# Array shape of the expert passes, masks and filler behind a recurrence on TensorE

## What was changed

`whole=True` becomes the default of `tiled`. Only the steps and the projections of x pass False. The projection of a slot is issued ahead of the expert passes instead of behind them. The filler of 768 columns becomes 640; that of 512, 192, 64 and 256 columns stays.

```diff
 def fill_behind(c, s):
     if c == 0:
-        return 512 if s in S_XP0 else 768
+        return 512 if s in S_XP0 else 640
     if s < S_MM:
-        return 512 if s in (S_MASK, S_MASK + 1) else 768
+        return 512 if s in (S_MASK, S_MASK + 1) else 640
     if s in S_XP:
         return 64 if c < LAST else 256
     return 192
...
-            def tiled(out, weights, moving, made, whole=False, **flags):
+            def tiled(out, weights, moving, made, whole=True, **flags):
...
-                tiled(pre[:, q, own], Wx_sb, x_of(c)[:, own], None, start=(i == 0), stop=True, skip_group_check=True)
+                tiled(pre[:, q, own], Wx_sb, x_of(c)[:, own], None, False, start=(i == 0), stop=True,
+                      skip_group_check=True)
...
-                tiled(sum_of(t, q, s), Wh_sb, last, summed, start=False, stop=True, skip_group_check=True)
-
-            def keep_busy(bank, left, whole=False):
+                tiled(sum_of(t, q, s), Wh_sb, last, summed, False, start=False, stop=True,
+                      skip_group_check=True)
+
+            def keep_busy(bank, left):
                 while left > 0:
                     n = min(left, 2 * D)
-                    tiled(bank[:, 2 * N:2 * N + n], ones[:, 0:128], ones[:, 0:n], None, whole, start=True, stop=True)
+                    tiled(bank[:, 2 * N:2 * N + n], ones[:, 0:128], ones[:, 0:n], None, start=True, stop=True)
                     left -= n
...
                     tiled(z[:, k % 2, 0:N], W1_pair[:, part % 2, own], (hm_hi, hm_lo)[part // 2][:, e, :], None,
-                          c == LAST, start=(e == 0 and part == 0), stop=False)
+                          start=(e == 0 and part == 0), stop=False)
...
                 for s in range(C):
                     step(c * C + s, q, s)
-                    ffn_slot(c - 1, 1 - q, s)
                     if c + 1 < NCH and s in S_XP:
                         project_x(c + 1, 1 - q, S_XP.index(s))
+                    ffn_slot(c - 1, 1 - q, s)
                     keep_busy(spare, fill_behind(c, s))
```

More of the change, by code:

```diff
@@ L484, in ffn_pass @@
                             pe.wait_ge(onehotT_ready, c + 1)
-                        tiled(z[:, k % 2, 0:N], b_part[:, k * 128:(k + 1) * 128], onehotT[:, :], z_made, c == LAST,
+                        tiled(z[:, k % 2, 0:N], b_part[:, k * 128:(k + 1) * 128], onehotT[:, :], z_made,
                               start=False, stop=True)
                     else:
-                        tiled(y[:, 0:N], b_part[:, H:H + D], onehotT[:, :], y_made, c == LAST, start=False, stop=True)
+                        tiled(y[:, 0:N], b_part[:, H:H + D], onehotT[:, :], y_made, start=False, stop=True)
                 elif layer == 0:
@@ L512, in ffn_pass @@
                     tiled(y[:, 0:N], W2_pair[:, part % 2, own], (gm_hi, gm_lo)[part // 2][:, k, e, :], None,
-                          c == LAST, start=(k == 0 and e == 0 and part == 0), stop=False)
+                          start=(k == 0 and e == 0 and part == 0), stop=False)
             def ffn_slot(c, q, s):
@@ L530, in ffn_slot @@
                             tiled(mask_of(half)[:, e, :], own.to_broadcast([128, 128]), ident16[:, 0:N],
-                                  mask_made if e == HALF - 1 else None, c == LAST, start=True, stop=True)
+                                  mask_made if e == HALF - 1 else None, start=True, stop=True)
                         if c == LAST:
@@ L536, in ffn_slot @@
                                 tiled(last_mask_copy(half)[:, e, :], own.to_broadcast([128, 128]), ident16[:, 0:N],
-                                      mask_copy_made if e == HALF - 1 else None, True, start=True, stop=True)
+                                      mask_copy_made if e == HALF - 1 else None, start=True, stop=True)
                 if s == S_MASK + 2:
                     tiled(z[:, 1, 128:128 + N], onehot[:, :, :].rearrange("p i e -> p (i e)"), ident16[:, 0:N],
-                          onehotT_made, c == LAST, start=True, stop=True)
+                          onehotT_made, start=True, stop=True)
                 for layer, k, e, part in passes_behind(s):
@@ L546, in ffn_slot @@
                     ffn_pass(c, layer, k, e, part)
-            keep_busy(spare, FILL_FIRST, True)
+            keep_busy(spare, FILL_FIRST)
             pe.wait_ge(head_x_loaded, 16)
-            tiled(first_sum, Wx_sb, x_of(0)[:, 0:B], None, start=True, stop=True)
+            tiled(first_sum, Wx_sb, x_of(0)[:, 0:B], None, False, start=True, stop=True)
             for s in range(C):
@@ L553, in _ @@
                 if s == 0:
-                    tiled(pre[:, 0, B:N], Wx_sb, x_of(0)[:, B:N], None, start=True, stop=True)
+                    tiled(pre[:, 0, B:N], Wx_sb, x_of(0)[:, B:N], None, False, start=True, stop=True)
                 if s in S_XP0:
@@ L570, in _ @@
                 if s == S_ROUTE:
-                    keep_busy(spare, FILL_ROUTING, True)
+                    keep_busy(spare, FILL_ROUTING)
                 elif s == S_MASK + 2:
-                    keep_busy(pre[:, 1, :], FILL_MASKING, True)
+                    keep_busy(pre[:, 1, :], FILL_MASKING)
 def kernel(**inputs):
```

## What the kernel has to compute

```python
xp = einsum('bld,de->ble', x, Wx)
h[t] = tanh(xp[:, t] + h[t-1] @ Wh)              # 512 steps, one after the other
idx = argmax(h @ Wr + br); onehot = one_hot(idx, 8)
a = gelu(einsum('bsd,edh->bseh', h, W1) + b1)     # 8 experts, 128 -> 384
y = einsum('bseh,ehd->bsed', a, W2) + b2          # 384 -> 128
out = x + einsum('bsed,bse->bsd', y, onehot)
```

## Baseline

| | before |
|---|---|
| time, median of 3 runs | 314.13 us |
| time of the profiled execution | 313.57 us |
| span of the profile | 311.7 us |
| PE busy | 307.7 us (99%), 8671 matmuls |
| PEld busy (weight loads) | 223.8 us (72%) |
| DVE busy | 106.6 us (34%) |
| ACT busy | 118.5 us (38%) |
| granted TensorE clock | 1.0 of full speed |

### One profiled run, no edit

How to read it: one execution, slowest core, us unless ns; L and a number is a source line. 1 busy time by engine, 2 the same in 40 slices (tenths; PEclk the granted TensorE clock), 3 DMA queues, 4 the chain that set the end, 5 groups by cost and what they waited for, 6 DMA issues and landing times.

```text
span 311.7 us, 18766 instructions
## 1 busy us (share of the span) xinstructions
PE 307.7 (99%) x8671; PEld 223.8 (72%) x8671; DVE 106.6 (34%) x553; ACT 118.5 (38%) x670; POOL 1.1 (0%) x15
## 2 busy tenths in 40 slices
PE   8999999999999999999999999999999999999996
PEld 6667777777777777777777777777777777777775
DVE  0764233232333223233241333223233231423334
ACT  3873333343333333333333333334333333333322
POOL 1000000000000000000000000000000000000000
PEclk9999999999999999999999999999999999999999
DMA  7700000000000000000000000000000000000000
GB/s 257 268 3 5 4 8 4 2 8 5 8 2 9 4 4 8 2 9 4 8 4 4 8 4 9 2 4 8 4 9 2 8 5 4 6 4 8 4 8 7
DMA packets 4414, 5.79 MB, mean 19 GB/s; under 512 B 2672, under 2 KB 2928, under 8 KB 4336
## 3 DMA queue, kind: packets, MB, share of 16 engines
q1 hardware_dynamic: 4112, 4.52, 4.4%
q10 hardware_dynamic: 224, 0.08, 0.1%
HBM read 4.07 MB, written 0.52 MB: 15 GB/s over the span
## 4 chain that ended last, share of the span: by engine, by line
PE 99%; issue 0%; DVE 0%
PE pre L456 45%; PE spare L456 24%; PE z L456 14%; PE y L456 13%; PE mask L456 2%; PE z L522 0%; DVE y_sb L411 0%
## 5 line engine op out<-in xcount | busy, mean ns | idle before, releaser
L456 PE MATMUL spare<-const-bfloat16-1.0 128*64 128x192 bf16 (+3 forms) x1466 | 159.8, 258 | 0.8 <-PEq L603 0.8
L456 PEld LDWEIGHTS pre<-state,head_h_sb 128*64 128x64 f32 x2044 | 101.1, 134 | 81.7 <-ACT state L257 72.4
L257 ACT ACTIVATE state<-pre 128x2 f32<-128x2 f32 x511 | 87.9, 172 | 182.4 <-PE pre L456 175.6
L456 PE MATMUL pre<-state,head_h_sb 128*64 128x2 f32 x2044 | 144.7, 208 | 0.1
L456 PEld LDWEIGHTS spare<-const-bfloat16-1.0 128*64 128x64 bf16 (+1 forms) x1466 | 78.8, 113 | 1.6 <-issue 0.8
L456 PE MATMUL y<-gm_hi,W_pair 128*64 128x64 f16 (+1 forms) x1488 | 55.5, 196 | 0.0
L456 PE MATMUL z<-hm_hi,W_pair 128*64 128x64 f16 (+1 forms) x1488 | 53.0, 196 | 0.0
L319 DVE CUSTOM_DVE_ANT_0 g_lo<-g,g_hi 128x64 f16<-128x64 f32 x48 | 10.8, 225 | 91.3 <-ACT g L282 91.3
L456 PEld LDWEIGHTS y<-gm_hi,W_pair 128*64 128x64 f16 (+1 forms) x1488 | 40.1, 112 | 0.0
L456 PEld LDWEIGHTS z<-hm_hi,W_pair 128*64 128x64 f16 (+1 forms) x1488 | 38.8, 112 | 0.3 <-DVE hm_hi L369 0.3
L456 PE MATMUL z<-hm_lo,W_pair 128*64 128x64 f16 (+1 forms) x744 | 30.6, 196 | 0.0
(11 more groups left out here) (58 smaller groups left out, 141.6 us busy)
## 6 DMA issues: line engine op xcount, KB each, us to landing
W_sb<-in_W_dram SPq DMA_DIRECT2D x3, 512.0 KB, 5.1
W_sb<-in_W_dram SPq DMA_DIRECT2D x6, 256.0 KB, 6.4
x_sb<-in_xT_dram SPq DMA_DIRECT2D x1, 480.0 KB, 7.9
out_dram<-y_sb SPq DMA_DIRECT2D x15, 32.0 KB, 1.5
b_sb<-in_bias_dram SPq DMA_DIRECT2D x1, 256.0 KB, 8.0
head_x_sb<-in_head_x_dram SPq DMA_DIRECT2D x1, 96.0 KB, 2.2
head_h_sb<-in_head_h_dram ACTq DMA_DIRECT2D x1, 65.0 KB, 2.4
small_sb<-in_small_dram SPq DMA_DIRECT2D x1, 8.0 KB, 7.7
```

The source lines that it names most:

```text
L257: nc.scalar.activation(state[:, q, s, :], sum_of(t, q, s), ACT.Tanh).then_inc(s_ready, 1)
L456: one = nc.tensor.matmul(out[own], weights[:, own], moving, **flags)
```

## Forecast, written ahead of the run

The prediction took the recurrence's 0.58 us latency per step as the bound. Slot overruns of 0.15 us in each of 15 chunks made 2.2 us, so 316.3 us, range 313.2 to 322.0.

## Measured

New time over old: 1.0224, so slower.

| | before | after |
|---|---|---|
| time, median | 313.94 us (4 runs) | 320.89 us (4 runs, 320.12 to 440.97) |
| time of the profiled execution | 313.57 us | 320.91 us |
| span of the profile | 311.7 us | 319.0 us |
| matmuls | 8671 | 5594 |
| PE busy | 307.7 us | 315.4 us |

The ratio to before is 1.0224, 95% interval 1.0206 to 1.0243: 7 us slower, with a third fewer matmuls. One of the four runs took 440.97 us at a mean granted clock of 0.622; the ratio is of the other three.

A forecast was written before the change was run, and what follows sets the result against it.

The forecast's parts named there:

- The bound: Each step's recurrence, 0.58 us of pure latency, bounds the kernel, not TensorE work; only what overruns that period counts.
- The way to the whole array: Behind a step, going from tiled fp32 product to first whole matmul: 0.21 us against 0.13 needed, so about 0.08 us.
- I take the same for the way back: Before the next step, the change from whole array back to tiles was also taken as about 0.08 us.
- The sum: Overruns of 0.10 us (router's slot), 0.04 (mask slot), about 0.01 (one-hot's): 0.15 us in each of 15 chunks, 2.2 us.
- The larger risk: If going from whole to tiles costs 0.12 us, not 0.08, most slots overrun by 0.01 to 0.03: near 322 us.
- The clock: A fall of the granted clock, 1.0 in all stretches before, was called less likely, since the columns streamed hardly fall.

## Review

### Why the time ended where it did, and what the prediction had of it

The kernel became 2.2% slower, 313.94 to 320.89 us, because the shape in which TensorE's array is used now changes twice in each of 512 steps, from column tiles of 64 for the step to the whole array of 128 columns for the expert work and the filler, and back: 0.08 us on the way to the whole array and 0.10 to 0.11 us back. A step's own chain (0.35 us to the tanh, 0.17 of tanh, 0.06 to the next step) leaves TensorE 0.58 us per step. A slot, TensorE's program from one step to the next, costs time only where it exceeds that. Ten of the 32 slots of each chunk, and all of the first chunk, had been filled up to it with filler, matmuls that nobody reads, and now need 0.59 to 0.71.

**The bound was right.** The prediction said that the steps' latency sets 0.58 us and that only slots which exceed it count. After, the slots with six passes are still 0.58 us, although their matmuls are half as many; that is 22 of 32.

**The way to the whole array was right.** The prediction took it as 0.08 us, from a 64-column product followed by a whole matmul behind the last step. In the slots, the first whole matmul starts 0.21 to 0.22 us after the step, where a tiled product does after 0.14.

**The step that failed: "I take the same for the way back".** The price of the way from the whole array to tiles was copied from the other direction, 0.08 us. Measured, 512 whole columns stream in 0.21 us and the tiled step starts 0.31 us after their start: 0.10. The trace of before had a row for this direction, in its first microseconds, at half speed (256 columns are 0.21 us apart there):

```profile
3.52 0.42 PE L456 MATMUL spare<-const-bfloat16-1.0 128*128 128x256 bf16 x1
3.87 0.30 PEld L456 LDWEIGHTS mask<-head_x_sb 128*64 128x64 f32 x4 [0.41 <-issue]
```

The tiled product waited for nothing that the profile shows, and came 0.14 us later than the stream of the whole matmul ahead of it. At half speed that is no price for full clock, but it spoke against 0.08. With the rounding of the other terms, every slot came out about 0.03 us longer than predicted:

| slot | predicted | measured |
|---|---|---|
| 640 columns alone | 0.57 | 0.60 |
| router's | 0.69 | 0.714 |
| mask | 0.63 | 0.66 |
| one-hot's | 0.59 | 0.625 |
| six passes | 0.54 | 0.58 |

0.03 us is small beside 0.58, but the slots of filler alone were predicted 0.01 us below it, so the error decides whether they count.

**The sum was also added up too low.** The prediction came to 0.15 us for each of 15 chunks, 2.2 us in all. Its own slot times exceed 0.58 by 0.11 (router), 0.05 in each of two mask slots and 0.02 (one-hot), which is 0.23 us a chunk. It left one mask slot out as late already, which a mean of 0.58 us in both before does not bear out. It put the first chunk at nothing, though a tiled projection and 512 columns come to 0.63 us by its prices in four of its slots. Taken in full, its prices give 3.6 us; with 0.10 instead of 0.08 for the way back, 5.5. Measured were 7.0 by the median times and 7.4 in the two traces: 0.41 us in each of the 15 chunks and 1.3 in the first, 0.5 of that in its very first slot, where TensorE, by the lengths of its matmuls, was still at half speed for most of the filler (640 columns in 0.67 us instead of 0.45).

**The larger risk was the real case.** The prediction gave 322 us for a way back of 0.12 us. It saw most slots overrun in that case; in fact the slots with six passes landed at exactly 0.58, and the time at 320.9. The range (313.2 to 322.0) held it, the central value (316.3) did not.

**The clock was put too low as a risk.** The prediction called a fall of the granted clock less likely, as the streamed columns hardly fell. One of four runs lost it (440.97 us, mean clock 0.622). The kernel before kept it in all its 23 runs.

The runs bear the cause out from both sides. With the filler alone put back on tiles, which takes the change out of every slot that holds only filler, those slots went back to 0.58 us and the kernel took 315.56 us beside 313.01 before. With less filler in the slots still late, 314.20 beside 313.29: the mask slots went from 0.64 and 0.62 to 0.58, so it is the length of TensorE's program that is late and no fixed delay. With 768 whole columns instead of 640, the slots grew from 0.60 to 0.65 us, and the one run at full clock took 325.03. With only the filler whole in the kernel before it took 335 us: then the passes, too, are cut off by a change, and the 22 slots of six passes go to 0.62. And with the steps on the whole array as well, at half speed, a whole step started 0.06 us after 64 whole columns, whose stream is 0.05; with tiled steps and less whole filler, also at half speed, the step started 0.15 us after 32 whole columns, whose stream is 0.03. So whole matmuls cost nothing on the way back where the shape stays.

The Trainium skill, TensorEngine Tiling (Array Packing), section Tiling Modes, says that a change of tiling mode, not just of tile, drains the TensorE. The traces fit that, and put 0.08 to 0.11 us on each change here at full clock. Next to nothing is seen between matmuls of one shape: a tiled step followed tiled filler 0.02 us after its stream. That the time goes into a drain, and not, for example, into a weight load that cannot run ahead across the change, is not shown by any run.

What stays open: what about the whole-array slots costs the clock. It goes with the filler: of the runs with the filler on the whole array, 14 of 20 ran at half speed for all or part of their time; with the filler on tiles and the passes whole, 1 of 14 did, and none of the 23 of the kernel before. The changed kernel with 768 columns, as many as before, lost it in three of four runs. No run separated the changes of shape from the number of matmuls or the columns of weights loaded.

### What to carry to other kernels

Keep one array shape through a latency-bound loop, or group the work by shape so that a period has as few changes as possible; count about 0.1 us for each change. Where filler fills a period to the brim, a few hundredths of a us decide in hundreds of slots, so price each direction of a change by its own row, look for that row in the whole trace, its first microseconds too, and where no row shows it, give the range to that term. Then add up every slot that exceeds the period. Halving the number of instructions is worth nothing where they were not what the slot waited for.

### What the runs showed of the hardware that was not expected

The price depends on what the change cuts off: 0.08 us from the tiled fp32 products to whole ones, 0.11 from tiled fp16 passes to whole filler, 0.10 to 0.11 from a whole stream to a tiled load. At half speed it is hardly more: a tiled product follows a step after 0.24 us there and a whole one after 0.32, again 0.08, and the way back took 0.12.

The clock is worth more than all else here. With the granted clock at 0.50 (1.2 GHz) a slot of six passes in the 768-column kernel takes 0.91 us (150.35 to 151.26) instead of 0.58. It fell 83 us into the run, though TensorE had no gap in its busy time, and stayed down until the recurrence was over.

The profiled executions of two kernels ran at half speed up to the end of the recurrence while the clock column showed 1.00 all along (less filler everywhere, 475.91 us; everything whole, 501.38 us). In the first, this stretch:

```profile
100.00:120.00 20.00, 20.00 (x244) 15.41 (x245) 4.35 (x27) 4.25 (x26) 0.00 (x0) 1.00 0.01 2
```

It holds 244 matmuls, where the kernel before has 583 of its half-size ones and full clock. The surer sign is the length of a known matmul group: two whole ones of 256 columns, 0.61 us instead of 0.39.

A whole fp32 product of two columns is also slower than two tiled ones side by side: at half speed the tanh started 0.60 us after it, against 0.46.
